# Down-weight transfers of a two-layer kernel, issued by ScalarE on its own queue

**Trace summary.** The page is one execution under the profiler, slowest core; times in us unless marked ns, Lnnn a source line. Parts: engine busy times, 40 slices in busy tenths (PEclk is TensorE's granted clock), DMA queues, the critical chain, the costliest instruction groups (busy, mean ns, idle before and its releaser), DMA issues.

```text
span 1140.8 us, 18431 instructions
## 1 busy us (share of the span) xinstructions
PE 933.5 (82%) x6018; PEld 584.7 (51%) x6018; DVE 820.2 (72%) x2014; ACT 713.2 (63%) x1209; POOL 455.2 (40%) x420
## 2 busy tenths in 40 slices
PE   4196898988996799998999999999787968885660
PEld 2053454545553456655556666665565635662440
DVE  3756275779778888786897899889787668762442
ACT  5668374795886776677878675696745376441220
POOL 1324233254235653374334633551531384333323
PEclk9598898989997999999999999999999989997885
DMA  5476401010011202323451345555367855877763
GB/s 204 150 212 210 153 20 56 19 57 1 2 56 61 93 20 72 104 86 90 124 151 36 104 125 161 154 183 156 104 194 213 265 182 176 241 247 234 242 208 103
DMA packets 103001, 150.25 MB, mean 132 GB/s; under 512 B 8435, under 2 KB 75507, under 8 KB 102907
## 3 DMA queue, kind: packets, MB, share of 16 engines
q1 hardware_dynamic: 96763, 132.29, 37.9%
q0 software_dynamic: 6144, 16.79, 4.7%
HBM read 104.48 MB, written 44.56 MB: 131 GB/s over the span
## 4 chain that ended last, share of the span: by engine, by line
PE 49%; DVE 14%; DMA 13%; ACT 10%; issue 6%; POOL 5%; SPq 2%; POOLq 0%; DVEq 0%; ACTq 0%
PE bank L757 15%; PE bank L758 14%; PE bank L759 14%; DMA xs<-sorted_x 4%; DMA yg<-sorted_y,row 3%; DMA downw<-down_dram 2%; DVE X L1739 2%; DMA gu_dram<-dt 2%; PE bank L775 2%; PE bank L1024 1%; PE bank L897 1%; POOL sorted_x L1896 1%; POOL hTl L1847 1%; POOL dt L1878 1%; SPq L642 1%
## 5 line engine op out<-in xcount | busy, mean ns | idle before, releaser
L1847 POOL TENSOR_TENSOR hTl<-sg,hTh 128x512 f16<-128x512 f32 (+1 forms) x88 | 110.0, 1251 | 268.5 <-ACT hTh L1167 268.3
L757 PE MATMUL bank<-yTh,Wh 128*128 128x512 f16 x256 | 101.8, 398 | 28.0 <-POOL yTl L1839 24.7
L757 PE MATMUL bank<-Wh,hTh 128*128 128x256 f16 (+1 forms) x352 | 98.2, 279 | 11.2 <-POOL hTl L1847 11.0
L1912 POOL DMA_INDIRECT yg<-sorted_y,row x64 | 68.1, 1064 | 96.6 <-DVE fin L1545 53.6
L758 PE MATMUL bank<-yTl,Wh 128*128 128x512 f16 x256 | 101.3, 396 | 0.0
L759 PE MATMUL bank<-yTh,Wl 128*128 128x512 f16 x256 | 101.1, 395 | 0.0
L758 PE MATMUL bank<-Wl,hTh 128*128 128x256 f16 (+1 forms) x352 | 98.0, 278 | 0.0
L759 PE MATMUL bank<-Wh,hTl 128*128 128x256 f16 (+1 forms) x352 | 97.8, 278 | 0.0
L757 PE MATMUL bank<-xTh,Wh 128*128 128x512 f16 (+1 forms) x224 | 86.0, 384 | 10.2 <-ACT sg L1160 5.5
L1160 ACT ACTIVATE sg<-bank 128x512 f32<-128x512 f32 (+1 forms) x88 | 52.4, 597 | 66.3 <-PE bank L759 57.0
L758 PE MATMUL bank<-xTl,Wh 128*128 128x512 f16 (+1 forms) x224 | 85.5, 382 | 0.0
(11 more groups left out here) (255 smaller groups left out, 2827.4 us busy)
## 6 DMA issues: line engine op xcount, KB each, us to landing
guw<-gu_dram SPq DMA_DIRECT2D x99, 352.0 KB, 3.7
downw<-down_dram SPq DMA_DIRECT2D x99, 176.0 KB
xs<-sorted_x SPq DMA_DIRECT2D x52, 256.0 KB
sorted_y<-ys SPq DMA_DIRECT2D x47, 256.0 KB, 3.5
sorted_x<-ys SPq DMA_DIRECT2D x2, 3072.0 KB, 15.7
pj<-in_wpack_dram SPq DMA_DIRECT2D x5, 996.5 KB, 4.8
xa<-in_x_dram SPq DMA_DIRECT2D x8, 512.0 KB, 4.0
mix<-in_x_dram SPq DMA_DIRECT2D x16, 256.0 KB, 3.4
```

The lines of the kernel that those rows point to most:

```text
L757: pe.matmul(dst, lhs[0], rhs[0], start=first, stop=False, skip_group_check=True)
L1847: pool.tensor_tensor(hTl[0:m, n % HR, :], sg[0:m, n % SR, :], hTh[0:m, n % HR, :], ALU.subtract).then_inc(h_lo, 1)
L1912: pool.indirect_dma_start(out=yg[g % NG][:], out_offset=None, in_=sorted_y[r % 2][0:tiles_in(r) * P, :], in_offset=at, bounds_check=tiles_ ...
```

**Starting point.**

| | before |
|---|---|
| median of 3 runs | 1136.4 us |
| the profiled execution, its own time | 1142.7 us |
| its span in the profile | 1140.8 us |
| TensorE busy | 933.5 us (82%) |
| VectorE busy | 820.2 us (72%) |
| ScalarE busy | 713.2 us (63%) |
| GpSimd busy | 455.2 us (40%) |
| chain of waits, by engine | TensorE 49%, VectorE 14%, DMA 13%, ScalarE 10%, issue 6%, GpSimd 5% |
| in that chain, DMA by line | xs 4%, yg 3%, downw 2%, gu_dram 2% |
| mean DMA rate | 132 GB/s |

**Reference program.**

```python
x = _layernorm(x + _L0_attn_ref(x, ...))   # gated linear attention by cumulative sums, then SwiGLU
x = _layernorm(x + _L0_ffn_ref(x, ...))    # base + low-rank experts, top 2 of 6
x = _layernorm(x + _L1_attn_ref(x, ...))   # projection, convolution, state scan, gate
x = _layernorm(x + _L1_ffn_ref(x, ...))    # below

scores = softmax(x @ gate_weight.T)                    # E = 8 experts, K = 2, H = 256, F = 176
topk_w, topk_idx = top_k(scores, K)                    # normed to sum 1, scattered into cw
g = silu(einsum('th,efh->tef', x, w_gate)) * einsum('th,efh->tef', x, w_up)
expert_out = einsum('tef,ehf->teh', g, w_down)
y = einsum('te,teh->th', cw, expert_out) + swiglu_shared(x)
```

**Modification.** The chain that transfers down weights moves from SyncE to ScalarE, with the same waits, the same two buffers and the same bytes. The fixed orders of all five engines and of the PSUM banks are laid anew (the letter D leaves the string of SyncE and enters that of ScalarE, mostly as DD after a step M; the letters of the other chains keep their numbers and change their places).

```diff
 ORDER = {
...
     "ACT": ...
-            "HAHHMHMAHMKAHAAMMAMMLLAMHKHKHKHLHHHAHAHAHHAAARRAAAMRRRRRRRKKRHMHRRKRMAARMKRRARMRRRRKRHKHMHMRRRRMRRRR"
+            "MHHMDDLLHHMMAMLLHHLMAMDDAAAHHMMAMHMAAAHMDDHHAMAAMHMHLMHRLMDDRMMMLMHMDDHMMHMDDMHHRARAHMDHAAHHRRAARRAH"
...
-            "MMMMMMMMMMMMMMMMMMMMMMMMMMMMMMMMMM"),
+            "MMMMDDMMMMMDDMMMMMDDMMMMMDDMMMDMM"),
...
     "SP": ...
-            "DYEGGMDDYGGMDDYGGMDDYGGZDDYGDMYDEDYMGEGMGGMDDYGGMDDYGGEMDDYGEGMDDYGGMDDYDDYEDYEYE"),
+            "MGGMYGGMYGGEMYGGEMZYGGMYGGMYGGMYEGGEMYGGMYGGMYGYZYMGGMGGMYGGEMYGGEMYGGMYGGMYEYEYYE"),
 }
...
-            def chain_down():
-                for j in range(2):
-                    sp.wait_ge(expert_out[j], experts_out(j))
-                for (r, p, a), g in m_tile.items():
-                    if p == 0 and a == 0:
-                        sp.wait_ge(expert_ok, r + 1)
-                    e = sp.value_load(expert[r % 2][0:1, 2 * p + a:2 * p + a + 1], min_val=0, max_val=E1 - 1)
-                    if g >= ND:
-                        sp.wait_ge(ys_ok, m_pair_of(g - ND) + 1)
-                    src = down_dram[bass.ds(e, 1)].rearrange("o q a h d -> (o q) (a h d)")
-                    sp.dma_start(downw[g % ND][0:FH].rearrange("p a h d -> p (a h d)"), src).then_inc(down_in[g % ND], 16)
-                    yield
...
-            merged(ORDER["ACT"], {"A": chain_a(), "H": chain_h(), "K": chain_k(), "L": chain_b(0), "R": chain_b(1), "M": chain_m(), "W": chain_w()})
+            def chain_down():
+                for j in range(2):
+                    act.wait_ge(expert_out[j], experts_out(j))
+                for (r, p, a), g in m_tile.items():
+                    if p == 0 and a == 0:
+                        act.wait_ge(expert_ok, r + 1)
+                    e = act.value_load(expert[r % 2][0:1, 2 * p + a:2 * p + a + 1], min_val=0, max_val=E1 - 1)
+                    if g >= ND:
+                        act.wait_ge(ys_ok, m_pair_of(g - ND) + 1)
+                    src = down_dram[bass.ds(e, 1)].rearrange("o q a h d -> (o q) (a h d)")
+                    act.dma_start(downw[g % ND][0:FH].rearrange("p a h d -> p (a h d)"), src).then_inc(down_in[g % ND], 16)
+                    yield
+
+            merged(ORDER["ACT"], {"A": chain_a(), "H": chain_h(), "K": chain_k(), "L": chain_b(0), "R": chain_b(1), "M": chain_m(), "W": chain_w(),
+                                  "D": chain_down()})
```

More of the change, by code:

```diff
@@ L158 @@
[L158 to L176, removed]
-            "DYEGGMDDYGGMDDYGGMDDYGGZDDYGDMYDEDYMGEGMGGMDDYGGMDDYGGEMDDYGEGMDDYGGMDDYDDYEDYEYE"),
-}
@@ L179 @@
[L179 to L186, removed]
+    "PE": ("AAAAAAAAAAAAAHHHAAHHAAAAAAAHHAHHHHHAHHAAHHHHHHHHHHHHHAAHHAAAAAAAHHKKAHKKAHAAHHHHHHHHHHHKHKHHKKHHHHAA"
+            "HHHLAAAAAAALHKKAHKKLHAHLKAHKALHHLHHHHLHHHHLHKKHLLHHHHHHHRRAARHLLLLHHRHRKKHALHHKKARALLLHAHKHKAARHKKAR"
+            "LLHRHRALHHHARLLAAHHHHHHHHQRRHRAAARHAHHLLLLHRRLMRHMLMHMHHHLRRMLMMMKKRAKKMAHMAHLHLKLKMAMAHMLAMHHHHMLMH"
+            "AMHKKAMMLLLAHHHHMMHMHMHHHMHHHMLLMHMHMRMHRHLMMMHQMHMHHMMHHMARAMHHHMHHARHARHAHARHKKAHAKKMHAHKRMKHRAMHK"
+            "KRMHRHAMMAHAMHHHHMMHRHHMLRLMMMHRMRMMMRLHLLLMHMRRRMLMMHMLMHHRRHMLLHMHMHMAKKMHAKKRHHALLAMHLMAKHKMHAMLA"
+            "MHKKAHAHLMHMHLAMLHLMMHAHHMAAMHMHHLLMHMHHHMMLHMHMRRMHQMHMMHMHHHMMMHHRRMHMHHHHMRHHRKKHHKKHRMHRHKMHKMRM"
+            "RHKKHMMMHMHRRRMHHHHHLHLHMMMMHLLMLLMMRMMRHMLLRRLMRLMMMRRMMMMRMLLHMKKLMMLMMKKMMMMHMHLMMMMLKLKLMMHMMKKL"
+            "LMMHLMMMMQHMHHHMMMRRRRMMRRMRRRRHHHMHHMMMHHMRMMRHMMRMRMMHMMMMMMMRMHMMMMMMMRRMRMMMMMMMRRMMMMRMMMHMQHMH"
+            "HMMMHHMMMMMMMMMHHMMHMMMMMMMMMMMMMMMMMMMMMMMMMMMMMMMMMMMMMMMM"),
@@ new lines @@
+    "ACT": ("AAAWWWWWWWWWAAAAAAAAAAWWWWWWWWAAAAAAWWWWAAAAAAWWWWWWWWAAHHHAAAHHAAAWAAAAWHHHWHAHHAAAAWHHWHAHHAAAWAAA"
+            "HHHAAHHAAAAAAAAAAKKHHAKAAAAHHHHAHHKHKHHKAAAAAAHHHAAHLHAAAAAAAAAALKKHHKLLALKLAAKALALHHLLLHAHHHLAAAKHH"
+            "AAAHLLLLLLLLLLHHLLHLRRAALLLRLRLHHLHRRLLRKRKLLHAAHLLALARRRRAKHRHAAKHKRKAARHHRARLRLRRRRRRRRRHHAHRRAAAA"
+            "RRHHAAAALLALAAHRRHDDHAHARRAAAARRHLLRLLLLLLLMLHMMHMHLRHRLLMLLLLLLKLKMMMALLLLMDDAALLLLKRMHHLKKMAMALALK"
+            "MHHMDDLLHHMMAMLLHHLMAMDDAAAHHMMAMHMAAAHMDDHHAMAAMHMHLMHRLMDDRMMMLMHMDDHMMHMDDMHHRARAHMDHAAHHRRAARRAH"
+            "HARRRKKRRAARAKMHHKARMKRRKRMHHRMRRRHAMMRMRRRRRAARMAMDDRAHHRAMLAAARHRAAALMMMHHRRHMDDMMMRRLLLLLLRMLLMDD"
+            "LMMMLHMMDDHRRHLLMLLLLLLLLMMMHHAKKMDDHHALLLLLKRLAALLAAMHHLMAKKMLLAMAKMDDHHLLAAALLMLHMHMMMDDHHAHMMAMAA"
+            "AHMLLAMDDAAAHMMHAAHMHLMRHMDDRMMMHMHMDDMMHRRHHRMDMDHHRMDHHRRRKKRRRHHRKMRHHRKMRKRRKRRRRMMHHRRRRRRHRMMM"
+            "MRRMDDHHRRRRHLLMMHMMHLLLLMDDLMLMLLMMRRLLRMDDLLMLLLLLLLLMMMRRLMDDLLLLHLRMMMMLLLMDDKKMMLLMMLMDDMMMLHML"
+            "LKLMDDMMMKKKMMDDMMHHLLMMMDDMMMMHHLMDDRRHMMRRRRMDMDRRRRMDRRRRRRRRRRRRMRRRRMMHHMRRRRHRMMMHHMMDDMRRMMMM"
+            "DDMMMRRMHMDDMRRMMMRMDDMMMMMDDMMMMMDDMMMMRRMDDMMMRMHMDDHMMMHMMDDMMMMHHMDDMMHMDMDMDMMMMMMMMMDDMMMMMDDM"
+            "MMMMDDMMMMMDDMMMMMDDMMMMMDDMMMDMM"),
@@ new lines @@
+    "DVE": ("WAAAWWWWWWWWWWAWWAWWWAAAAAWAAWAAAAWAWWWWAWWWAAWWHHWWWHAWAHHWAAAAHAAAWAAHAAHAWHHWWAHAAHKKKKKHKKAAKKKA"
+            "AAAAHAAHAAHAAKAHHKKKKKHKHKAHKKAAHHLKKKKKLKKAAKKKKHLLAALAAALAALAAHAAHALLHLKLLKLHLKKKKLKAHHLLLKKHHRRAA"
+            "LLKLKRKLLKLKLRLLKLRLHLLKLRLRLRKRKRHRKKRHRLRKLLKLHLRKLLKKRKHLKRLKARKARHRAAAAARAARAARAARALRLHLHHHQRQQA"
+            "RHRAARLRRLRLRHRHKLKLKLLRLMLRRRMRLHLRLRLMMLHLRHRLMKKLLLKKRMMMRKRKKLLKMLHLLRMLKMLLMLALHLALMLHMLKMLLKKA"
+            "AMKKLKLAAAHAALAAHAAMAMMMLHLHHKLLKHMMHMALLMKRHHLLMLMMQMQQHMMHKRKLMHARARHRHRRRRRRKKHRKKRREEKKEKKMHERMK"
+            "EARKEAMKEEKKKMHRKREEKAAAAMMMKRARAARAAMAARARHRMRHHHLERRERMMRMHRRLRMRARMMLKMLHLRLHLRRRMRLMMLRLRLLMLHLR"
+            "RHMKLKELLKLKMMMHAKKKKKARRLRLHLMKMLLHLMLKLMLKLRLKLLHLKLKLMKKMHKALMKALLMLLLHLAAAAMAMAAMAAMAAHAHHLLHMML"
+            "LMHLMRQMQQHMMHMKKHKRHLMMRHRRMHRRRHKKRRRKKRRHKKRKKMEEHRMEEKREKREREKEMMEKKKHKERERMMMMRKKRRERERHRRHRHRH"
+            "RLMRMLMMRERLELELLELMLMLEMMRLELLRLELEKMKRRRLRLLLRRMMMRRKEEHKRRLRMMMMLKLELLELKMMLKLMLMLKLELLKMLMMLMLKK"
+            "RHLMMMHHKLLLMLKLLMMKKKLLMMKLLKLHQMQQMMMKKHLRRMMRRRRRMRRRRRRRRREHREREMEHEEMMEHMHRRRRMMMREMRERMERMMEMR"
+            "EREMMMRHMRRRMRHMRMMHMMRMEEMRRREREEMMMMRREEEEEMMEMRRMEERRRMMMQMQQMHMHMRMMMMMHMMHHMMMMEEMEEMMEMEEMEEEE"
+            "MMMEEMMMMMMMMMEEEEEMMMEMEEEEEMMEEMMMMMEEEEEEEEEEEEE"),
@@ new lines @@
+    "POOL": ("AAAAAAAAAHHAAAHHHHHHAAAAAHHAKAAHHHHHHAAAAAKHHAKAAHHHHAAHAAHAKLLLHLHKLLHLLAHHLHAKARRRHHRAAAAAHRQQQHRQ"
+            "HQQQRQARKRHHLLLLHALHALHLHLKHHAALHAAAHHQQQQHQQQHQQQHQQQHQQKQHAEEEEEEHAEEAHKHRRRRAAEHRAHARHARRRHKHHLLL"
+            "LAHLHLALLKHALHHAAHAAHHQQQQQQQHQQQHQQQHKQQQHEEHEEHEEEEHRRRRHKEEEERRHHEEEEERRRKLLLLHELLLLLHKHQQQQQQQQQ"
+            "QQQQQQQHEEEEEEERRRREHHREEEERHRREEEREEEQQQQQQQQHHHEEEEEEEEEEEEEEEEEEEEEEEEEEE"),
+    "SP": ("AWZWWWWWAWWWWWXWAXWXWXWXZXTZXXAZZTAZZTAZTGGGZMZEMGGMGGMYGGMAYGGMYGGMZYTGGYMZZYGGGYYMMGAGMGGYMGZTGMYG"
+            "GMYZGZGYMGEGMEYGGMYGGMYGGMYZGGTYMGGZYZGYYMMGGMGGMYEZETGGMYGGMYGGMYGGMYGGMYEGGMEYGGZYMGGMYGGYGYYMMZGG"
+            "MGGYMGGMYGGEMYGGEMZYGGMYGGMYGGMYEGGEYMGGMYGGMYGYZYMGGMGGMYGGEMYGGEMYGGMYGGMYEYEYYE"),
+}
@@ new lines @@
+BANKS = ("2345672345672345675624376254376524736524736254736254736254762534723457234532754632754763254763254632"
+         "7543725432547253475634562735426742674323363675763446462627257425346725426573465757353275537275274263"
+         "7426356435774535732564764732654326523535436536436246346753467534267534267532467365732746527465675247"
+         "5637724657432567432567432567452747526435726354725463732463657367237642573573645732647327623762354763"
+         "4275632476527242762767265723723452376237645237642576345235476234765325472735432746532674532675432675"
+         "4325425742367265347265347537246536752367523765327566732567325674632574326435647364672342734726432756"
+         "4327564375256743265327645327645327575634724375273423423425364237642376543276543274365274365267546372"
+         "537253746253746253746253746253746253746253746253")
@@ L746, in chain_y @@
                         yield
-            merged(ORDER["SP"], {"A": chain_a(), "Z": chain_z(), "T": chain_t(), "E": chain_e(), "W": chain_w(), "X": chain_x(), "M": chain_m(), "G": chain_gu(),
-                                 "D": chain_down(), "Y": chain_y()})
+            merged(ORDER["SP"], {"A": chain_a(), "Z": chain_z(), "T": chain_t(), "E": chain_e(), "W": chain_w(), "X": chain_x(), "M": chain_m(), "G": chain_gu(), "Y": chain_y()})
             sp.wait_ge(stored, 16 * U)
```

**Estimate beforehand.** The prediction took TensorE to set the pace in dense stretches and pairs to wait for weights from 990 to 1117 us, with DMA 0.76 busy. It summed 1136.4 + 15 exposed issue time - 10 earlier landing = 1141 us, range 1118 to 1162.

**Outcome.** The edit cost 1.9% of the run time.

The kernel got slower: 1155.97 us (median; 1153.8 to 1163.62 in 4 runs) against 1136.68 us for the kernel before in the same comparison, a ratio of 1.0186, 95% interval [1.0149, 1.0224], so 19.3 us.

What follows compares the result with a forecast made beforehand.

Steps and rivals of the forecast that it cites:

- Forecast of slower: Whole kernel: 1141 us against 1136.4, chance 0.44 for slower by over 0.5%, 0.24 for within 0.5%.
- Size of the standstill: ScalarE's stream: 99 issues at 0.353 us plus a 0.48 us expert-number read each, estimated 82 us more for ScalarE.
- Share exposed: Before 990 us, where ScalarE feeds TensorE's operands: a quarter of some 60 us of new issue time exposed, costing 15 us.
- Gain of 10 us from a second queue: Down loads land earlier, taking back 10 of TensorE's 23.6 us idle on them; SyncE no longer blocked on ys is included.
- the prediction's own sum: Whole kernel: 1136.4 us before, plus 15 exposed issue time, minus 10 from earlier landing, gives 1141 us.
- The way to a faster time that it named: Down loads on own queue land in about 2.84 us, issues hidden in ScalarE's idle time: 1113 us; faster's chance 0.32.
- The chain from ys to the load keeps these two steps: Between ys and the down load, number read and issue remain, only on another engine, so little is saved there.
- The re-laid orders as mere spread: All engines' fixed orders are laid anew; counted as spread around the forecast, with no term in its sum.

**Why the prediction was right in direction and too small in size.**

**The cause.** ScalarE runs its stream in a fixed order, and a transfer issued from it stops that stream: by the medians 0.48 + 0.15 + 0.02 us to read the expert number and 0.04 + 0.03 + 0.54 us to issue, 1.26 us a tile, and 1.48 us on the average, for the 43 reads right behind an issue took 0.98 us. For 99 tiles these rows add up to 146 us. That standstill is the main cause of the 19.3 us, and it is shown from three sides: with the issues back on SyncE and the new orders kept, the kernel took 1136.92 us (1.0012 of before); with the issues on ScalarE and its own queue but no read and a fixed address, 1135.09 us (1.0012); with SyncE issuing everything and ScalarE only doing useless reads in the same places, 141 us in all, 1156.06 us (1.018, against 1.0186 for the change).

**Forecast of slower: right, by the mechanism that was named.** It was a weak forecast, 1141 us or 0.4% with a chance of 0.44 for slower by over 0.5%; measured were 1.86%. The prediction held that issue time moves into the stream of an engine that feeds TensorE, and that part of it, before 990 us, is exposed. With the same orders the kernel with ScalarE's issues finished 94 fewer matmuls between 460 and 990 us than the one with SyncE's, worth an estimated 15.5 us of the 16.8 us by which their profiled spans differ, and at the last copy to ys it was 16.5 us late. The loss does build up in the dense stretches and not in the tail. TensorE's waits show it too; in the stretch from 460 to 990 us of the kernel after (us in total, times, longest):

```profile
PE bank L743 <- ACT sg L1146: 9.3, 6, 4.3
...
PE bank L743 <- ACT pj L1227: 6.7, 2, 4.0
```

and the same two waits with the issues back on SyncE, together 5.4 us in place of 16.0:

```profile
PE bank L708 <- ACT sg L1111: 3.9, 3, 1.6
...
PE bank L708 <- ACT pj L1192: 1.5, 2, 1.1
```

**Size of the standstill: too small.** The prediction took 0.83 us an issue from SyncE's rows, 82 us in all; on ScalarE it was 1.48 us on the average, 146 us. The same instruction with an address from a register took 0.541 us there against 0.353 us on SyncE, the reads right behind an issue took about 1 us, and the small register steps were left out.

**Share exposed: too large, and the cost came out by luck.** The prediction put some 60 us of issue time before 990 us and exposed a quarter of it, which gave 15 us. The trace has 106 us of it before 990 us, and the lag by then was an estimated 15.5 us, 15%. Too low a price and too high a share cancelled. That share holds for the orders that the change laid anew. With the old orders and the same move the kernel took 1198.98 us (1.0545), so the move costs three times as much where nothing is laid around it.

**Gain of 10 us from a second queue: this step failed.** The prediction took back 10 us of TensorE's idle time that ended on the down loads. That idle time went from 23.6 to 21.3 us only, and in the same new orders it was shorter with the issues on SyncE, 12.8 us. With the standstill nearly gone the kernel on two queues (1.0012, [0.9981, 1.0042]) was no faster than the one on the common queue (1.0012, [0.998, 1.0045]). Without this credit the prediction's own sum gives 1151 us; measured were 1155.97. What is left, under 5 us, no run accounts for; the two profiled spans differ by 16.8 us where the medians differ by 19.3. The way to a faster time that it named, every load landing early and the issues hidden, fails on the same two numbers. The Trainium skill, "DMA: Bandwidth & Descriptors", section "Issuing engines are not separate DMA queues", says that transfers begun by different engines run on the same 16 DMA engines and interleave, and that beginning them from several engines saves only the time to begin them. The two equal ratios of 1.0012 fit its first half, though they don't show it. As to its second half, the time saved on SyncE was worth nothing here: the kernel with SyncE's issues and useless reads on ScalarE took 1.018 of before and the change 1.0186. The time spent on ScalarE instead cost 1.86%.

**"The chain from ys to the load keeps these two steps": failed in part, without effect on the total.** In the tail the second issue began 2.5 us after the copy to ys, where SyncE had the second load on its way after 1.5 us. But the kernel whose loads were issued by SyncE, and in which ScalarE only stood still, lost as much, and the lag hardly grew in the tail, so no measurable part of the loss comes from later loads.

**The re-laid orders as mere spread: right.** They alone gave 1.0012. They are by no means idle, though: in them the move costs 19 us, in the old orders 62 us.

Open stays why the move costs as much as 62 us in the old orders. Useless reads of 95 us in all gave 21 us there, and issues without a read, 38 us in all, gave 12 us, while reads and issues of 147 us gave the 62; how the rest divides into the longer standstill and the late loads was not tried.

**What to carry to other kernels.**

A transfer begun by a compute engine is paid in that engine's stream, together with the register reads that its address needs; price it by the whole group of sequencer rows and by their sum, not by medians (here 1.48 us a tile, where the medians give 1.26 and the issue alone on SyncE 0.35) and look for it under the engine's queue in the chain of waits, since busy time doesn't count it. A second queue showed no net gain here, so look for a wait that ends late because its transfer stands behind others before you count on one; a cheap test keeps the orders and moves the issue alone. An idle gap put down to another engine may be the engine's own sequencer (one of 2.68 us held 2.46 us of reads and issues), so look when the named engine was done.

**What was unexpected of the hardware.**

- An issue with an address from a register took 0.541 us (median of 99) on ScalarE and 0.353 to 0.359 us on SyncE; on ScalarE with a fixed address it took 0.359 us.
- A read of one number into a register of ScalarE took 0.98 us (median of 43) right behind an issue, 0.46 us (median of 56) elsewhere between issues, and 0.28 us in a row of reads.
